# Macaron layer on one core: fetches spread over the steps, rows scaled on ScalarE, two one-hot sets in 16-bit layouts

**Profiler page.** How to read it: one execution, slowest core, us unless ns; L and a number is a source line. 1 busy time by engine, 2 the same in 40 slices (tenths; PEclk the granted TensorE clock), 3 DMA queues, 4 the chain that set the end, 5 groups by cost and what they waited for, 6 DMA issues and landing times. The chain is left out here.

```text
span 860.9 us, 14686 instructions
## 1 busy us (share of the span) xinstructions
PE 651.8 (76%) x4966; PEld 475.2 (55%) x4966; DVE 498.1 (58%) x1286; ACT 377.4 (44%) x862; POOL 299.3 (35%) x309
## 2 busy tenths in 40 slices
PE   4227897999984888988887776887779799869500
PEld 4216696999972244444443332443669789857500
DVE  2765477334542878887888689851447833414111
ACT  0303642444431176577775854475364244323200
POOL 5024740767727700100001000070252077771175
PEclk9988898999996598799998898799789999988855
DMA  6123783888845653245344332232268488864322
GB/s 225 49 96 109 202 239 94 235 215 241 239 140 137 180 137 98 77 136 125 88 134 106 111 92 64 68 82 86 60 175 220 121 242 235 239 177 134 112 75 63
DMA packets 105274, 121.82 MB, mean 141 GB/s; under 512 B 11184, under 2 KB 87472, under 8 KB 104944
## 3 DMA queue, kind: packets, MB, share of 16 engines
q1 hardware_dynamic: 87664, 98.05, 39.1%
q0 software_dynamic: 9088, 18.63, 9.0%
q10 hardware_dynamic: 8448, 4.20, 1.6%
HBM read 89.37 MB, written 31.20 MB: 140 GB/s over the span
## 5 line engine op out<-in xcount | busy, mean ns | idle before, releaser
L526 POOL DMA_INDIRECT xe<-normed_rows,idx x156 | 148.9, 955 | 248.6 <-DVE idx L438 192.3
L925 DVE TENSOR_REDUCE mx<-banks 128x2 f32<-128x512 f32 x256 | 163.5, 685 | 19.6 <-PE banks L806 16.8
L845 ACT ACTIVATE PT<-banks 128x512 f32<-128x512 f32 x256 | 140.9, 603 | 61.1 <-PE banks L817 60.1
L539 POOL DMA_INDIRECT rows<-slots_out,slot x128 | 123.7, 967 | 79.0 <-DMA slots_out<-ye 39.5
L683 DVE TENSOR_TENSOR hidT<-banks,act 96x256 f32<-96x256 f32 (+1 forms) x92 | 34.8, 378 | 156.0 <-ACT act L654 155.9
L621 PE MATMUL banks<-WR,hidT 128*128 128x128 f32 x936 | 123.4, 280 | 1.1 <-ACT ye L662 1.1
L621 PEld LDWEIGHTS banks<-WR,hidT 128*128 128x128 f32 x936 | 115.7, 197 | 3.6 <-issue 1.4
L604 PE MATMUL banks<-xeT,WR 128*96 128x256 f32 (+1 forms) x368 | 88.6, 365 | 27.9 <-DVE hidT L683 27.9
L804 PE MATMUL banks<-KS,QS 56*128 56x256 bf16 x256 | 73.8, 304 | 37.2 <-DVE mx L925 33.2
L599 PE MATMUL banks<-xeT,WR 128*128 128x256 f32 (+1 forms) x368 | 89.5, 367 | 10.8 <-issue 9.7
L498 POOL TENSOR_TENSOR rough<-var,half_power 128x16 f32<-128x16 f32 x6 | 17.6, 2925 | 226.0 <-DVE var L258 226.0
(11 more groups left out here) (160 smaller groups left out, 915.2 us busy)
## 6 DMA issues: line engine op xcount, KB each, us to landing
WR<-in_experts SPq DMA_DIRECT2D x92, 544.0 KB, 4.6
stacks<-split SPq DMA_DIRECT2D x32, 384.0 KB, 3.2
slots_out<-ye SPq DMA_DIRECT2D x64, 128.0 KB
QS<-stacks SPq DMA_DIRECT2D x64, 112.0 KB
KS<-stacks SPq DMA_DIRECT2D x64, 112.0 KB
normed_rows<-xn ACTq DMA_DIRECT2D x16, 256.0 KB, 2.6
xe<-normed_rows,idx POOLq DMA_INDIRECT x156, 3.6
rows<-in_xt SPq DMA_DIRECT2D x2, 1024.0 KB, 9.5
```

The source lines that it names most:

```text
L526: eng.indirect_dma_start(xe[:, i % XR, a, :], None, normed_rows[h], bass.IndirectOffsetOnAxis(ap=idx[h][:, tile:tile + 1], axis=0))\
L539: eng.indirect_dma_start(rows[:, k, t, :], None, slots_out[h], bass.IndirectOffsetOnAxis(ap=slot[h][:, k, t:t + 1], axis=0))\
L845: eng.activation(PT[:, u % 4, 1 - k].rearrange("p t n -> p (t n)"), PS[f % 3], ACT.Exp, scale=scale).then_inc(s_exp2, 1)
L925: eng.tensor_reduce(mx[:, :, e, pair], PS[3 + e][:, :].rearrange("p (q n) -> p q n", q=2), AX.X, ALU.max).then_inc(s_max, 1)
```

**Starting point.**

| quantity | before |
|---|---|
| median of the timed runs | 862.71 us |
| profiled execution, its time | 862.72 us |
| its span | 860.9 us |
| PE, DVE, ACT, POOL busy | 651.8, 498.1, 377.4, 299.3 us |
| PE busy of 30 us, 260 to 290 us | 17.69 us |
| PE busy of 200 us, 400 to 600 us | 159.78 us |
| PE busy of 40 us, 600 to 640 us | 29.50 us |
| PE busy of 57 us, 715 to 772 us | 49.60 us |
| PE and POOL busy of 49 us, 812 to 861 us | 0.00 and 30.79 us |

**Computes.**

```python
x = x + 0.5 * ffn(layernorm(x))      # x: (16, 256, 128)
x = x + attn(layernorm(x))           # 16 heads of 8, softmax over 256
x = x + 0.5 * ffn(layernorm(x))

def ffn(x):                          # 4096 tokens, 8 experts, hidden 352
    scores = softmax(x @ gate_w.T)
    _, sel = top_k(scores + expert_bias, 2)
    top = take_along_axis(scores, sel, axis=1)
    routed = x[token] * top[:, None]         # sorted by expert
    y = (silu(routed @ w1[e]) * (routed @ w3[e])) @ w2[e]
    return zeros.at[token].add(y)
```

**Change tried.** The one-hot sets lose the three parts of the coefficient and are laid out with the 32 choices innermost, in 16 bits. ScalarE writes each normed row twice, already multiplied by the coefficient of its first or second choice, so VectorE no longer scales what was fetched. GpSimd's fetches are issued one at a time at loads and attention steps; the adding of results goes by quarters of the tokens (finish_group) instead of halves.

```diff
-XR = 12
+XR = 16
+LEAD = 5
...
+        count = sb("count", [P, P, KT], BF16)
+        hot = sb("hot", [P, P, KT], BF16)
+        there = sb("there", [P, NT, KT], BF16)
+        brow = sb("brow", [P, 2, NT, KT], BF16)
...
+        def finish_group(eng, q):
+            h, per = q // 2, TH // GC
+            for c in range(q % 2 * 2, q % 2 * 2 + 2):
+                combine_part(eng, h, h, c)
+                yield
+                for i in range(c * per, (c + 1) * per):
+                    eng.wait_ge(s_comb, GC * h + c + 1)
                     chain[0] += 1
                     eng.bn_stats(stats6[:, i, :], X[:, h * TH + i, :]).then_inc(s_dve, 1)
                 yield
-            tiles = slice(h * TH, (h + 1) * TH)
-            yield from norm_sums(eng, h, amean[:, tiles])
-            yield from norm_root(eng, n, h, arstd[:, tiles])
+            t = group(q)
+            tiles = slice(h * TH + t.start, h * TH + t.stop)
+            yield from norm_sums(eng, h, t, amean[:, tiles])
+            yield from norm_root(eng, 2 + q, h, t, arstd[:, tiles])
...
+            over_k = lambda a: a[h][:].unsqueeze(1).to_broadcast([P, TOP_K, TH])
+            wait(eng, s_xr, KT * g)
+            eng.tensor_tensor(factor[:], coef[:], over_k(rstd), ALU.mult).then_inc(s_coef, 1)
+            eng.tensor_tensor(offset[:], coef[:], over_k(shift), ALU.mult).then_inc(s_coef, 1)
...
-            link(eng, eng.tensor_tensor(there[:], tileb[:].unsqueeze(2).to_broadcast([P, KT, NT]),
-                                        iota[:, 0:NT].unsqueeze(1).to_broadcast([P, KT, NT]), ALU.is_equal))
-            yield
-            eng.tensor_tensor(brow[:, 0], there[:], CT[:, C_TOK:C_IOTA].unsqueeze(2).to_broadcast([P, KT, NT]),
-                              ALU.mult).then_inc(s_hot, 1)
+            nk = [P, NT, KT]
+            link(eng, eng.tensor_tensor(there[:], tileb[:].unsqueeze(1).to_broadcast(nk), count[:, 0:NT, :],
+                                        ALU.is_equal))
+            yield
+            eng.tensor_tensor(brow[:, 0], there[:], tokb[:].unsqueeze(1).to_broadcast(nk), ALU.mult).then_inc(s_hot, 1)
             eng.tensor_scalar(brow[:, 1], there[:], CT[:, C_PART:C_PART + 1], None, ALU.mult).then_inc(s_hot, 1)
             yield
-            for v in range(3):
-                eng.tensor_tensor(brow[:, 2 + v], there[:], partb[:, v].unsqueeze(2).to_broadcast([P, KT, NT]),
-                                  ALU.mult).then_inc(s_hot, 1)
-                yield
-            for c in range(4):
-                part = slice(c * KT // 4, (c + 1) * KT // 4)
-                shape = [P, KT // 4, P]
-                eng.tensor_tensor(hot[:, part, :], iota[:].unsqueeze(1).to_broadcast(shape),
-                                  posb[:, part].unsqueeze(2).to_broadcast(shape), ALU.is_equal).then_inc(s_hot, 1)
+            for c in range(2):
+                part = slice(c * P // 2, (c + 1) * P // 2)
+                eng.tensor_tensor(hot[:, part, :], posb[:].unsqueeze(1).to_broadcast([P, P // 2, KT]),
+                                  count[:, part, :], ALU.is_equal).then_inc(s_hot, 1)
                 yield
...
+            eng.wait_ge(s_hot, 4 * (g + 1))
+            for i in range(KT):
+                last = eng.matmul(PS[7][:, 0:2 * NT].rearrange("p (v j) -> p v j", v=2), hot[:, :, i], brow[:, :, :, i],
+                                  start=i == 0, stop=i == KT - 1)
+                if i == KT - 1:
                     last.then_inc(s_inv, 1)
-                yield
+                if i % 8 == 7:
+                    yield
...
         def route_scalar(eng, g):
             for _ in range(16):
                 yield
             eng.wait_ge(s_shift, g + 1)
             eng.activation(weight[:], shifted[:], ACT.Exp).then_inc(s_exp, 1)
-            yield
+            for _ in range(22):
+                yield
             h = g % HALVES
-            if g:
-                eng.wait_ge(s_xn[(g - 1) % HALVES], 16 * RG * ((g - 1) // HALVES + 1))
-            for i in range(TH):
-                eng.activation(xn[:, i, :], X[:, h * TH + i, :], ACT.Identity, bias=shift[h][:, i:i + 1],
-                               scale=rstd[h][:, i:i + 1]).then_inc(s_xr, 1)
-                if i % 4 == 3:
-                    eng.wait_ge(s_xr, TH * g + i + 1)
-                    eng.dma_start(normed_rows[h].rearrange("(t p) d -> p t d", p=P)[:, i - 3:i + 1, :],
-                                  xn[:, i - 3:i + 1, :]).then_inc(s_xn[h], 16)
-                if i % 2 == 1:
-                    yield
-        def root_gpsimd(eng, n):
+            eng.wait_ge(s_coef, 2 * (g + 1))
+            for i in range(KT):
+                k, t = i // TH, i % TH
+                if t % 4 == 0:
+                    wait(eng, s_xn[t // 4], 16 * (TOP_K * g + k))
+                eng.activation(xn[:, t, :], X[:, h * TH + t, :], ACT.Identity, bias=offset[:, k, t:t + 1],
+                               scale=factor[:, k, t:t + 1]).then_inc(s_xr, 1)
+                if t % 4 == 3:
+                    eng.wait_ge(s_xr, KT * g + i + 1)
+                    eng.dma_start(routed_rows[h].rearrange("(t p) d -> p t d", p=P)[:, i - 3:i + 1, :],
+                                  xn[:, t - 3:t + 1, :]).then_inc(s_xn[t // 4], 16)
...
+        def gathers_in(eng, g):
+            h = g % HALVES
+            eng.wait_ge(s_idx, g + 1)
+            for c in range(RG):
+                eng.wait_ge(s_xn[c], 16 * TOP_K * (g + 1))
+            for i in range(g * NL, (g + 1) * NL):
+                _, l, w, row = load_of(i)
+                wait(eng, s_xt, i - XR + 1)
+                for a in range(w):
+                    tile = row // P + a
+                    eng.indirect_dma_start(xe[:, i % XR, a, :], None, routed_rows[h],
+                                           bass.IndirectOffsetOnAxis(ap=idx[h][:, tile:tile + 1], axis=0))\
+                       .then_inc(s_xe[i % XR], 16)
+                    yield
...
-            def scaled(i):
-                g, l, w, row = load_of(i)
-                eng.wait_ge(s_xe[i % XR], landed(i))
-                for a in range(w):
-                    x, tile = xe[:, i % XR, a, :], row // P + a
-                    eng.tensor_scalar(x, x, sc[g % HALVES][:, tile:tile + 1], None, ALU.mult).then_inc(s_scaled, 1)
-            scaled(first)
-            scaled(first + 1)
             for i in range(first, last):
-                if i + 2 < last:
-                    scaled(i + 2)
...
+        def expert_gpsimd(eng, g, ins):
+            first = g * NL
+            ins = chained(ins, gathers_in(eng, g + 1))
+            outs = gathers_out(eng, g)
+            if g == 0:
+                for _ in range(8):
+                    next(ins)
+            wanted = KT // 2 if g == 0 else KT
+            for i in range(first, first + 2 * NL):
+                wait(eng, s_xt, i + 1)
+                j = i - first
+                if j == 2:
+                    root_gpsimd(eng, (1, 7)[g // 2], 1)
+                next(ins, None)
+                if j < NL + 3 or i % 2 == 0 or wanted == 0:
+                    next(ins, None)
+                if j >= NL + 3:
+                    for _ in range(1 + (g > 0) * (i % 2)):
+                        if wanted:
+                            next(outs)
+                            wanted -= 1
+            for _ in ins:
+                pass
+            if g == 0:
+                root_gpsimd(eng, 2, 0, group(0))
+                for n in range(KT // 2, KT):
+                    wait(eng, s_max, n - KT // 2)
+                    next(outs)
+                root_gpsimd(eng, 3, 0, group(1))
+            else:
+                for _ in outs:
+                    pass
+                for _ in gathers_out(eng, g + 1):
+                    pass
...
+            root_gpsimd(pool, 0, 0)
+            expert_gpsimd(pool, 0, gathers_in(pool, 0))
+            outs = gathers_out(pool, 1)
+            for n in range(KT):
+                wait(pool, s_exp2, PAIRS * (n // (KT // 2)) * PAIRS + 2 * (n % (KT // 2)))
+                next(outs)
+                if n % (KT // 2) == KT // 2 - 1:
+                    root_gpsimd(pool, 4 + n // (KT // 2), 1, group(2 + n // (KT // 2)))
+            root_gpsimd(pool, 6, 0)
+            ins = gathers_in(pool, 2)
+            for n in range(2 * LEAD):
+                pool.wait_ge(s_exp2, min(2 * PAIRS * BATCH, 2 * PAIRS * (BATCH - 1) + 2 * n))
+                next(ins)
+            expert_gpsimd(pool, 2, ins)
...
+            link(dve, dve.tensor_copy(count[:], CT[:, C_IOTA:C_END].unsqueeze(2).to_broadcast([P, P, KT])))
...
-            done = finish_half(dve, 0, 0, 2)
+            done = finish_group(dve, 0)
             expert_vector(dve, 0, HALVES * NL,
                           (chained(route_norm(dve, 1, 1), route_vector(dve, 1, 1)), early(0), NL - 2),
-                          (done, late(1), -1))
+                          (done, late(1, 2, 15, 21, 22), -1))
             for _ in done:
```

(115 more changed lines are left out.)

64 lines of the change are left out of this document (8 added, 56 removed).

**Forecast.** TensorE was taken as busiest inside the stages, VectorE as setting the start's end, GpSimd's fetches the tail. Terms -5 (start), -9 (spread fetches), -9 (less VectorE work), +4 (moved fetches) gave about -19 us: 843 us, range 829 to 859.

**After the run.** Change in run time: -3.6%.

The changed kernel took 831.08 us (median of 10 runs, 823.33 to 1254.17) where the kernel before took 862.93 us (852.88 to 871.35, 10 runs). The ratio is 0.9635, 95% interval 0.9588 to 0.9682. One run at 1254.17 us stood far outside and is left out of the ratio; its cause is open. The profiled execution took 826.74 us, with a span of 824.9 us.

What follows compares the result with a forecast made beforehand.

Steps and rivals of the forecast that it cites:

- The start: Before the first expert stage: indices 7 us earlier, first fetch 4 us earlier, 1 us from scaling off the path; -5 us.
- The bound by the rows: At the start: ScalarE's 32 scalings end near 51 us and land near 53, so the first fetch moves 4 us, not 7.
- The late result fetches: Second expert stage: GpSimd issued result fetches too late, TensorE lost 10.1 us; spreading them removes nearly all, 9 us.
- Less VectorE work: Expert stages: lighter routing and no scaling on VectorE give perhaps 3 us in each.
- the forecast's strongest counter-case: Attention waits for thin fetches, doubled scalings delay ScalarE's exponentials: some 25 us lost, near 875 us; slower by over 1%: 0.07.
- Attention: Attention stage: lighter VectorE work gives perhaps 3 us; sixteen fetches moved there, needed at its first steps, cost about 4 us.
- The tail: After the second expert stage, GpSimd alone fetches the last group's results: 49 us, expected to stay.

**Why the prediction was right in its range, and where it missed.**

**The main cause.** Less work on VectorE, not GpSimd's new order, carries most of the result. With VectorE's old one-hot work (three more products and the compares at their old rate) and its multiplication of every fetched tile both put back into the changed kernel, the time was 858.3 us, 0.9913 (0.9887 to 0.994) of before, so they account for 0.028 of the 0.0365 gained, some 24 of 32 us. The one-hot work alone is worth 18.6 us (0.985 with it back), the multiplications alone some 7.5 us (0.9722). These are differences of two ratios, each good to about 6 us.

**The second cause is where the adds stand.** In the kernel before with nothing changed but that VectorE's adds of the third group's results (group 2) move from loads 9 and 13 to 12, 17 and 22, the last quarter behind the loads, the time was 847.5 us, ratio 0.981 (0.9738 to 0.9883), and the second expert stage 190.2 us in place of 202.6. Summed with the two above, 0.019 + 0.028 is 0.047, more than 0.0365. So VectorE's work is worth 24 us by putting it back into the changed kernel, and 15 us (0.981 less 0.9635, with everything else in the change) by moving the adds first. The work put back is no exact undo: TensorE waited 10.7 us for VectorE in the first stage with it, and 8.8 us in the kernel before. By the stages of the profiled executions there is hardly an excess: the work put back makes 23.7 us (start 6.5, first stage 7.1, second stage 10.1) and the adds 12.4 us, together 36.1 us, where the three stages lost 35.8 us. How much of the excess by ratios is scatter and how much the inexact undo is not separated.

Point by point:

- *The range and the size.* Forecast 843 us (829 to 859), measured 831.1, inside but 12 us below the forecast and 2 us from its lower end. The sum was -19 us, the measured difference -32. That the range held is in part luck. Of the -19 us, 9 were credited to spread fetches, which pay nothing by themselves; the gain came because the same change also moved the adds. Against that the term for VectorE's work in the expert stages was too small by more than half.
- *The start, forecast -5 us: measured -6.4, by another way.* The forecast had the indices 7 us earlier and the first fetch 4 us earlier, bounded by the scaled rows' landing near 53 us. The indices came 5.7 us earlier (51.3 in place of 56.9 us), since TensorE's products no longer overlap the compares, which the forecast did not reckon with. The bound by the rows was right in kind. The last scaling ended at 49.6 us, 1.4 us sooner than reckoned, but the first fetch came at 55.8 us, only 1.5 us before the 57.2 us of the kernel before. Four weight loads of 544 KB, now issued at 47.8 us, shared the DMA engines with the last stores. From first fetch to first transpose 4.1 us passed in place of 9.0. Between 57.2 and 66.2 us the DMA engines had been 0.82 busy in the kernel before, with the weight loads beside the fetches; from 55.8 to 59.9 us they were 0.29 busy after. That the weight loads are the reason is read from the two traces; about 1 us of it is the multiplication on VectorE, which put back made the start 1.1 us longer.
- *The late result fetches, forecast -9 us from spreading them: the place was right, the remedy wrong.* VectorE's wait of 11.2 us for them, and a smaller one of 3.3 us, were the fault. But with GpSimd's bursts of before put back into the changed kernel, the second stage took 182.7 us against 182.5, and with GpSimd's old order in both expert stages and at the head of attention the ratio was 0.9597 (0.9532 to 0.9662). Moving the adds alone gained 12.4 us in the stage, and took TensorE's wait for VectorE from 19.1 to 6.8 us. The forecast counted only the largest wait, of 10.1 us. Behind that gap the granted clock was 0.50 (1.2 GHz) from 777 to 782 us, but TensorE's busy time in the stage was the same without the gap (177.35 us, before 177.43), so the clock adds nothing to the term that shows.
- *Less VectorE work, forecast -3 us in each expert stage: the term that was mis-sized.* The first stage, where no add was in the way, lost 9.3 us, and with both parts of the work put back 7.1 us of it went; in the second stage that was 10.1 us. The one-hot work alone put back cost 4.1 and 6.4 us, the multiplied tiles 1.5 and 3.1 us. The products and compares sat in a few neighbouring loads, where VectorE had no slack. The forecast gave one round figure for the stage and did not look at these loads. The lines stand below.
- *A term that was left out: ScalarE.* Before, the exponential of the routing and up to eight row scalings a load stood together. ScalarE loaded its tables twice and TensorE stood 4.22 us for it in the first stage and 4.50 us in the second. The changed kernel puts 22 ticks between the exponential and the scalings, and takes at most five of them at a load. Its longest waits of that kind are 0.5 and 0.7 us. ScalarE does twice the scalings, and no wait of TensorE over 0.7 us shows for it; the forecast's strongest counter-case, 25 us lost by late exponentials and thin fetches, did not come. What the term gained is not shown: no run undid it alone, and with VectorE's work put back and ScalarE's program left as changed the first stage took 191.0 us against 193.3, 2.3 us, little more than the scatter.
- *Attention, forecast -3 us and +4 us: neither shows.* It took 347.1 us against 347.4. VectorE's work there fell by only 2.6 us, and no wait of VectorE for result fetches appears in it, though sixteen of these fetches had moved there. With the fetches in a row again it took 350.5 us, which the scatter between kernels that share this stage (350.4 with only a later edit) does not tell apart.
- *The tail, forecast to stay: 51.4 us in both.* Forty us of it are 32 fetches at 1.25 us each, behind the last store.

The kernel before by stretches of 10 us (columns as in the table of stretches above: length, busy us of TensorE, its weight loads, VectorE, ScalarE and GpSimd, granted clock, DMA share, GB/s). VectorE is 9.79 us busy of 10, TensorE stands idle 2.4 us, and in the next 10 us 2.3 us more, at a mean granted clock of 0.66, between the levels of 1.2 and 2.4 GHz:

```profile
126.00:136.00 10.00, 7.64 (x54) 6.58 (x52) 9.79 (x17) 3.58 (x9) 0.00 (x0) 1.00 0.55 142
136.00:146.00 10.00, 7.72 (x41) 6.62 (x42) 8.58 (x19) 1.05 (x4) 0.00 (x0) 0.66 0.28 77
```

ScalarE's part, timeline of the kernel before:

```profile
95.58 1.28 ACT L652 ACT_TABLE_LOAD   x1
96.88 0.38 ACT L652 ACTIVATE act<-banks 128x256 f32<-128x256 f32 x1
...
97.31 0.37 ACT L643 COPY xeT<-banks 128x256 f32<-128x256 f32 x1
...
97.78 2.05 PE L599 MATMUL banks<-xeT,WR 128*128 128x256 f32 x4 [4.22 <-issue]
```

The bracket on the last line names "issue", not ScalarE: the matmul started 0.47 us after ScalarE's copy of its operand began, and that copy stood in ScalarE's program behind the scalings and a table load.

**What to carry to other kernels.**

A wait that stands in an engine's program costs by where it is put; before a supplier's order is rebuilt, move the consumer past the moment at which the supply is complete, and measure that alone. Judge work taken from an engine by the loads it stands in, not by the engine's share of the stage: 7.8 us a group, 31 us in all, packed into a few loads and into the chain of the start cost 18.6 us over the kernel, while 38.7 us spread over all the loads cost 7.5. When a step is brought forward, look at what else becomes ready with it and shares its queue.

**What the runs showed of the hardware that had not been expected.**

- The index products got slower with 78 columns in place of 195. The 32 of them took 4.84 us in the first expert stage, where they had taken 3.29 us, at a granted clock of 1.00 after and 0.90 before. The load of the one-hot operand took 148 ns in the median in place of 97 ns; it is now read with a step of 32 elements, where it stood element by element before. No run changed the step alone. At the start this is hidden, 4.86 us after and 4.82 before, since there the products of the kernel before followed the four compares of 1.2 us one by one. The new layout also lets no product start before the last compare: from the end of the compares to the indices 5.7 us passed (45.56 to 51.28), before 2.3 us (54.66 to 56.94). The two lines, before and after:

```profile
143.51 3.29 PE L472 MATMUL banks<-brow,hot 128*128 128x195 bf16 x32
```

```profile
125.02 4.84 PE L459 MATMUL banks<-brow,hot 128*128 128x78 bf16 x32
```

- Stores of scaled rows took 4.5 us to land in the median, where the stores of normed rows had taken 2.6 us. The last one at the start took 6.2 us, beside the weight loads. By the Trainium skill, page "DMA: Bandwidth & Descriptors", section "SWDGE vs HWDGE vs iDMA", each DMA engine goes round-robin between its queues. The trace agrees in so far as the store waited longer while the DMA share was 0.93 (47.8 to 55.8 us).
- A conversion of 4096 elements from 32 to 16 bits, with each source element read 32 times, took 2.29 us, 0.56 ns an element. It stands ahead of VectorE's other work at the start. It cost little or nothing there, since it shortened VectorE's wait for ScalarE's exponential, from 4.05 to 1.77 us.
